# ScalarE writes the parts of u to DRAM, and u_stack is loaded tile by tile with one transfer for each part

### What is the reference?

```python
proj = x @ x_proj_w.T + x_proj_b
dt_r, Bm, C = jnp.split(proj, [D_RANK, D_RANK + N], axis=-1)
dt = jax.nn.softplus(dt_r @ dt_proj_w.T + dt_proj_b)
A = -jnp.exp(A_log)
dA = jnp.exp(jnp.einsum('bld,dn->bldn', dt, A))
dBX = (dt * x)[..., None] * Bm[:, :, None, :]
# h[l] = dA[l] * h[l-1] + dBX[l], along each sequence
y = jnp.einsum('bldn,bln->bld', h, C)
x = _layernorm(x + y)
x = _layernorm(x + x @ (ternary(w) * alpha).T + bias)
```

### What does the change do?

ScalarE issues the two writes of a chunk's u_parts right behind the activations that made the last part. A load of u_stack covers one tile of 128 rows and one part, and writes it to all the pairs that use this part (48, 48 or 32 partitions) by a broadcast source: 12 transfers a chunk instead of 16, with the same bytes. Each tile has its own semaphore, and TensorE waits for a tile at the first unit that needs it, where it waited for half a chunk.

```diff
-        u_out, u_in = [sem("u_out0"), sem("u_out1")], [sem("u_in0"), sem("u_in1")]
+        u_out, u_in = [sem("u_out0"), sem("u_out1")], [sem(f"u_in{t}") for t in range(LT)]
...
-            def u_save(c, q):
-                sp.wait_ge(u3_ok[q], c + 1)
-                t0 = c * LT + q * QT
-                sp.dma_start(u_scr[t0:t0 + QT].rearrange("t c p d -> p (t c) d"),
-                             u_parts[q][:].rearrange("p t c d -> p (t c) d")).then_inc(u_out[q], 16)
-
-            def u_load(c, q):
-                sp.wait_ge(u_out[q], 16 * (c + 1))
-                t0 = c * LT + q * QT
-                src = u_scr[t0:t0 + QT].rearrange("t c (l k) d -> c l t (k d)", l=BL)
-                for p in range(PAIRS):
-                    sp.dma_start(u_stack[c % 2][p * BL:(p + 1) * BL, q * (NBL // 2):(q + 1) * (NBL // 2), :]
-                                 .rearrange("p (t k) d -> p t (k d)", t=QT), src[UPART[p]]).then_inc(u_in[q], 16)
+            def u_load(c, t):
+
+                if t % QT == 0:
+                    sp.wait_ge(u_out[t // QT], 16 * (c + 1))
+                for part in range(PARTS):
+                    first, copies = UPART.index(part), UPART.count(part)
+                    src = u_scr[c * LT + t, part].rearrange("(l k) d -> l (k d)", l=BL).unsqueeze(0)
+                    sp.dma_start(u_stack[c % 2][first * BL:(first + copies) * BL, t * (LS // BL):(t + 1) * (LS // BL), :]
+                                 .rearrange("p k d -> p (k d)"),
+                                 src.to_broadcast([copies, BL, LS // BL * D])).then_inc(u_in[t], 16)
...
                 if s == 9 and exists(nxt):
-                    u_save(nxt, 0)
-                    u_save(nxt, 1)
-                    u_load(nxt, 0)
+                    for t in range(QT):
+                        u_load(nxt, t)
...
                     c_load(nxt, 0, 2, "prod_ok", None)
-                    u_load(nxt, 1)
+                    for t in range(QT, LT):
+                        u_load(nxt, t)
...
             b_load(0)
-            u_save(0, 0)
-            u_save(0, 1)
-            u_load(0, 0)
-            u_load(0, 1)
+            for t in range(LT):
+                u_load(0, t)
...
+            def u_save(c, q):
+                act.wait_ge(u3_ok[q], c + 1)
+                t0 = c * LT + q * QT
+                act.dma_start(u_scr[t0:t0 + QT].rearrange("t c p d -> p (t c) d"),
+                              u_parts[q][:].rearrange("p t c d -> p (t c) d")).then_inc(u_out[q], 16)
...
                 if k == 9:
                     for q in range(2):
                         u_part(c, q, 2, S["urest_ps"], 4 * c + q + 3, u3_ok[q])
+                    for q in range(2):
+                        u_save(c, q)
...
-                if g == 0 and ls in (0, NLS // 2):
-                    pe.wait_ge(u_in[ls // (NLS // 2)], 16 * PAIRS * (c + 1))
+                if g == 0:
+                    pe.wait_ge(u_in[ls], 16 * PARTS * (c + 1))
```

### Where does the old version spend its time?

One profiled execution on the slowest core, in us unless ns is written; L12 is line 12 of the kernel. 1 busy time (PEld: TensorE's weight loads), 2 busy tenths in 40 slices (PEclk: granted clock), 3 DMA queues, 4 the chain that ended last, 5 costly groups with the idle time before them and its releaser, 6 DMA issues. The chain is left out here.

```text
span 936.6 us, 19707 instructions
## 1 busy us (share of the span) xinstructions
PE 725.6 (77%) x7170; PEld 604.2 (65%) x7170; DVE 730.1 (78%) x886; ACT 594.3 (63%) x1141; POOL 805.9 (86%) x808
## 2 busy tenths in 40 slices
PE   3357689697887969788696978879696977969685
PEld 1156577576766757676676767667575866757663
DVE  5048788888787878878787787878889887879982
ACT  4555666667675666767566676756667776665623
POOL 1159898999989899998989999898999999899881
PEclk8559999998999989999998999989999999999997
DMA  2595939495684929377492947749294875829301
GB/s 65 116 204 117 241 88 196 111 206 155 130 251 108 258 46 244 121 169 210 102 255 65 218 137 165 216 105 254 59 224 135 199 183 124 232 65 233 133 1 45
DMA packets 157059, 144.86 MB, mean 155 GB/s; under 512 B 85986, under 2 KB 128292, under 8 KB 156964
## 3 DMA queue, kind: packets, MB, share of 16 engines
q1 hardware_dynamic: 156964, 143.62, 62.3%
HBM read 119.98 MB, written 23.59 MB: 153 GB/s over the span
## 5 line engine op out<-in xcount | busy, mean ns | idle before, releaser
L596 DVE TENSOR_TENSOR_SCAN states<-decay,dbx 128x1024 f32<-128x1024 f32 x256 | 583.8, 2283 | 83.8 <-PE dbx L739 32.3
L404 POOL TENSOR_TENSOR states<-states,c_all 128x1024 f32<-128x1024 f32 x256 | 604.0, 2360 | 21.5 <-DVE states L596 1.6
L739 PE MATMUL dbx<-b_diag,u_stack 128*128 128x64 bf16 x4096 | 292.5, 255 | 109.8 <-DVE states L596 86.1
L739 PEld LDWEIGHTS dbx<-b_diag,u_stack 128*128 128x128 bf16 x4096 | 258.4, 127 | 165.2 <-DVE states L596 105.7
L422 ACT ACTIVATE decay<-dtt,a_neg 128x508 f32<-128x508 f32 x512 | 333.8, 706 | 0.0
L754 PE MATMUL y<-ident,states 128*128 128x128 f32 x2048 | 288.9, 287 | 9.1 <-DVE xs L618 9.0
L754 PEld LDWEIGHTS y<-ident,states 128*128 128x128 f32 x2048 | 242.1, 151 | 10.8 <-issue 10.1
L518 ACT ACTIVATE xs<-xs,shift,rstd 128x256 f32<-128x256 f32 x128 | 69.6, 591 | 49.0 <-POOL shift L362 48.9
L583 DVE TENSOR_TENSOR dbx<-dbx,past 128x8 f32<-128x8 f32 x240 | 39.1, 163 | 67.0 <-POOL past L376 33.5
L458 ACT ACTIVATE u_parts<-misc 128x512 bf16<-128x512 f32 x96 | 51.7, 584 | 52.5 <-PE misc L817 52.4
L376 POOL TENSOR_TENSOR past<-a_first,states 128x8 f32<-128x8 f32 x192 | 41.3, 215 | 42.2 <-DVE states L596 41.9
(11 more groups left out here) (62 smaller groups left out, 496.1 us busy)
## 6 DMA issues: line engine op xcount, KB each, us to landing
c_all<-c_scr SPq DMA_DIRECT2D x128, 512.0 KB, 8.3
u_stack<-u_scr SPq DMA_DIRECT2D x256, 128.0 KB, 7.2
u_scr<-u_parts SPq DMA_DIRECT2D x32, 384.0 KB, 3.7
xt<-in_x_t SPq DMA_DIRECT2D x16, 512.0 KB, 13.5
xs<-in_x SPq DMA_DIRECT2D x16, 512.0 KB, 12.6
out_y<-xs SPq DMA_DIRECT2D x16, 512.0 KB, 7.0
b_diag<-b_scr SPq DMA_DIRECT2D x256, 8.0 KB
b_scr<-b_parts SPq DMA_DIRECT2D x64, 32.0 KB, 1.9
```

The costliest lines, as they stand in the source:

```text
L404: nc.gpsimd.tensor_tensor(hs[:], hs[:], c_all[:, g // H, ls], ALU.mult).then_inc(S["prod_ok"], 1)
L596: nc.vector.tensor_tensor_scan(out=states[n % 4][:].rearrange("p g l -> p (g l)"), data0=decay[g][:, ls].rearrange("p g l -> p (g l)"), da ...
L739: last = nc.tensor.matmul(dbx[n % 2][:, b, :, k::LS // BL].rearrange("p g l -> p l g"), u_stack[c % 2][:, blk, h * P:(h + 1) * P], b_diag[ ...
```

### How long did it take before?

| | before |
|---|---|
| time, median of 3 runs | 941.02 us (939.42 to 942.92) |
| the profiled execution: its time, its span | 938.4 us, 936.6 us |
| GpSimd (POOL) busy | 805.9 us, 86% |
| VectorE (DVE) busy | 730.1 us, 78% |
| TensorE (PE) busy | 725.6 us, 77% |
| ScalarE (ACT) busy | 594.3 us, 63% |
| u_stack loads | 256 of 128 KB, median 7.2 us from issue to landing |
| u_scr writes | 32 of 384 KB, median 3.7 us |
| mean granted TensorE clock | 0.931 of full |

### What happened to the run time?

Change in run time: +34.4%.

The changed kernel takes 1264.37 us (median; 1259.16 to 1270.70) where the kernel before takes 940.26 us on the same chips: a ratio of 1.344, 95% interval 1.337 to 1.352. The profiled execution took 1260.84 us with a span of 1258.8 us.

A forecast was written before the change was run, and what follows sets the result against it. GpSimd, busy 86% of the span, was taken to set the pace. From 941 us, 8 for the start and 2 for TensorE's later u_stack waits came off, 1 for ScalarE's issues was added: 932 us, range 926 to 937.

The forecast's parts named there:

- one tile of 0.5 MB at 129 GB/s with all engines busy, 4.1 us: Chunk 0, TensorE's first fill: waiting for one tile takes 4.1 us instead of 8.1, 4 us won.
- up to 2 us less as they reach 48 partitions: Chunk 0's u_stack loads: writing 48 or 32 partitions, not 16, may lift the rate; tile in 2 us, up to 2 more won.
- the start, which I counted as 7 to 9 us won: Chunk 0 up to the first scan: earlier write, one-tile wait and wider transfers together gain 7 to 9 us, say 8.
- the loads hide behind the chunk before: Steady part: each chunk hides its u_stack loads behind the chunk before; only chunk 0 has nothing to hide them behind.
- The way to slower that I named: ScalarE's issues land wholly on the scans' path: 941 + 17 - 8 = 950 us; chance of slower 0.04.
- priced the two issues at 1.07: ScalarE, each chunk: two issues of about 0.53 us, 17 us over 16 chunks, counted as 1 us because of slack.
- 2.9 us from the earlier write: Chunk 0: ScalarE writes u_scr at about 33 us, so SyncE starts loading near 38.9, 2.9 us won.
- all of the run moves with the start: After chunk 0's first scan: everything of chunk 0 behind it moves with the start's gain, say 8 us.

### Why was the prediction wrong?

**The main cause.** The new loads of u_stack carry the number of copies as the first dimension of their source, 3 or 2, and each of them was spread over only 3 or 2 of the 16 DMA engines: a DMA share (the mean busy share of the 16) of 0.19, which is 3/16, and 78 GB/s while they ran at the start, where the old loads had a share of 1.05 and 129 GB/s. With 48 or 32 rows in front, and so no row repeated, and all other parts of the change kept, the kernel took 928.2 us; with 3 or 2 in front and no row read twice, it took 1261.6 us (both load rows that the algorithm doesn't want, with the same work); the changed kernel takes 1264.4 and the kernel before 940.3. The Trainium skill, in "DMA: Bandwidth & Descriptors", section "Why a DMA increments its semaphore by 16 and not by 1", has the rule: the number of engines is the largest up to 16 that divides the slowest dimension larger than 1 of both sides. The Trainium skill, on the same page in section "Rules for kernel authors", says that a leading broadcast of c copies "confines the whole DMA to at most c engines". The share of 0.19 and the two runs agree with both.

**The step that failed.** I took the rate of the new loads from the old ones: one tile of 0.5 MB at 129 GB/s with all engines busy, 4.1 us, and up to 2 us less as they reach 48 partitions. I asked how many partitions a transfer writes and how many bytes it moves, and not how it is divided over the engines. That all 16 were busy was a property of the old transfers, whose sources had 16 rows in front. The 129 GB/s were meant as a floor and became 63 to 80, and the start, which I counted as 7 to 9 us won, won 1.5.

**Where the time went.** I also took it that the loads hide behind the chunk before. At 129 GB/s a chunk's 2 MB take 16 us; by an estimate from the 63 to 80 GB/s they take 26 to 33 us now, and what is queued behind them waits. I had put this at nothing. SyncE needed 12.05 us to issue six loads of a chunk, where the run with 48 rows in front needed 3.71; the load of xs, the chunk's rows of x that VectorE adds y to, went out 25.9 us after the first u_stack load (11.1 before), and VectorE went on only 20.1 us after that. VectorE's waits for xs came to 20.7 us a chunk, 310.6 us in all for 7.3 before, against 322 us more of span. This share is read from the traces; no run moved the load of xs ahead of the others. TensorE's waits for u_stack, 195.5 us for 22.0 before, lie in part in the same stalls, so that loading xs first would not win back all of it: in one chunk followed through, some 8 of 21.65 us would have stayed, by an estimate from the trace.

**The way to slower that I named.** ScalarE's issues of the two writes fall on the scans' path, 950 us: not what happened. With the two writes alone moved to ScalarE the kernel took 939.7 us for 940.9, and ScalarE stood still for 0.64 us a chunk where I priced the two issues at 1.07.

**What was right, as far as it goes.** The start, in kernels without the 3 in front. I forecast 2.9 us from the earlier write, 4 from waiting for one tile, and up to 2 from the wider transfers. With the writes alone moved, the loads started 3.3 us earlier, and TensorE's first fill, its first product with u_stack, 3.9 us earlier. With 48 rows in front the first fill came 4.5 us behind the first issue (10.35 before: 5.9 us won, against 4 to 6 forecast), and at 45.38 us for 52.21. That kernel came out at 928.2 us beside 940.9, a ratio of 0.9935 (0.988 to 0.999), near the 932 forecast for the change. In the changed kernel itself the start won only 1.5 us (50.74 for 52.21), and the next tiles lost it again.

**What stays open.** I took it that all of the run moves with the start. With 48 rows in front it did in the trace: VectorE's first addition to xs came 9.7 us earlier than before in the first chunk and in the last. With one load for each pair of parts and each tile (16 rows in front, the right result) it came 9.7 us earlier in the first chunk and 0.9 in the last, and that kernel took 934.9 us for 940.9, a ratio of 1.002 (0.998 to 1.007). With the writes alone moved, 3.7 us earlier became 1.3 us later. Each is one trace, and why the lead shrinks, no run was made to tell.

### What carries over to other kernels?

Before you merge several transfers into one with a broadcast source, look at its first dimension (by the Trainium skill's rule above, at that of both sides): here it, and not the count of bytes or partitions, set over how many DMA engines the transfer was spread. In the profile this showed, for 3 in front, as a DMA share of 3/16 and a rate of about 3 times 26 GB/s while almost only these transfers ran. Slow loads in a queue are paid for by the next urgent load issued behind them, so look for the loss at a wait that the change doesn't touch.

### What did the runs show of the hardware that I had not expected?

- Transfers with 3 or 2 in front of their source kept three engines busy, broadcast or not: share 0.18 to 0.20 and 63 to 80 GB/s; with 48 or 32 in front about 1 and 209 to 262 GB/s.
- The issue itself is held up behind slow transfers: the start's 12 u_stack issues took 17.63 us with 3 or 2 in front and 5.58 us with 48 or 32, on the same destinations.
- Full engines are not the same as a full rate. Writing groups of 16 partitions, the loads of 128 KB of the kernel before moved 129 GB/s at a share of 1.05; loads of 64 KB onto the same groups moved 131 to 156 GB/s at a share of 0.44 to 0.55. Why the larger ones cost twice the engine time for a byte, no run here was made to tell.
- ScalarE lost 0.64 us to two issues of 0.96 us together, as the first went out while an activation was still running.
